# A two-layer decoder: the probabilities of the relative cross-attention cut into pieces of 125, 94, 94, 94 columns

### What does this kernel compute?

```python
sim = einsum('bihd,bjhd->bhij', q, k) * SCALE + einsum('bihd,ijd->bhij', q, rel_k[dist]) * SCALE
attn = softmax(sim)                                    # 77 text columns
out = einsum('bhij,bjhd->bihd', attn, v) + einsum('bhij,ijd->bihd', attn, rel_v[dist])
out = out + stream(Wk_ip, Wv_ip, ctx_i) * (tanh(alpha) + 1.0)   # 16 image columns
out = out + stream(Wk_ap, Wv_ap, ctx_a) * (tanh(beta) + 1.0)    # 282 audio columns
return out.reshape(b, nq, INNER) @ Wo + bo
```

### Which lines change?

The cuts of the 407 columns move from 128, 256 and 384 to 125, 219 and 313, so that the first piece ends where the audio columns begin, and the audio is in three equal pieces of 94. The transposes, the products and the value loads follow these cuts. Per sequence there are five value loads (77, 16, 94, 94, 94 rows) in place of six (77, 16, 3, 128, 128, 23 rows).

```diff
-    CHUNKS = [(at, min(P, PW - at)) for at in range(0, PW, P)]
+    PIECE = AUD // 3
+    CHUNKS = [(0, AUD_AT)] + [(AUD_AT + i * PIECE, PIECE) for i in range(3)]
     NCH = len(CHUNKS)
-    REST = CHUNKS[-1][1]
...
-                first = P - AUD_AT
                 if piece == 0:
                     sp.dma_start(to[0:TEXT, 0, :], store["v_text"][t:t + TEXT, :]).then_inc(done, 16)
                     sp.dma_start(to[IMG_AT:AUD_AT, 0, :], store["v_image"][b * IMG:(b + 1) * IMG, :]).then_inc(done, 16)
-                    sp.dma_start(to[AUD_AT:P, 0, :], store["v_audio"][au:au + first, :]).then_inc(done, 16)
-                elif piece < NCH - 1:
-                    at = au + first + (piece - 1) * P
-                    sp.dma_start(to[:, piece, :], store["v_audio"][at:at + P, :]).then_inc(done, 16)
                 else:
-                    sp.dma_start(to[0:REST, piece, :], store["v_audio"][au + AUD - REST:au + AUD, :]).then_inc(done, 16)
+                    at = au + (piece - 1) * PIECE
+                    sp.dma_start(to[0:PIECE, piece, :], store["v_audio"][at:at + PIECE, :]).then_inc(done, 16)
...
-                    pe.wait_ge(v_loaded[b % 2], 16 * 6 * (b // 2 + 1))
+                    pe.wait_ge(v_loaded[b % 2], 16 * 5 * (b // 2 + 1))
```

### Where does the old version spend its time?

How to read it: one execution, slowest core, us unless ns; L and a number is a source line. 1 busy time by engine, 2 the same in 40 slices (tenths; PEclk the granted TensorE clock), 3 DMA queues, 4 the chain that set the end, 5 groups by cost and what they waited for, 6 DMA issues and landing times. The chain is left out here.

```text
span 2326.6 us, 47128 instructions
## 1 busy us (share of the span) xinstructions
PE 2078.4 (89%) x15092; PEld 1652.5 (71%) x15092; DVE 1481.7 (64%) x5658; ACT 1087.4 (47%) x3626; POOL 856.9 (37%) x1392
## 2 busy tenths in 40 slices
PE   4999999999799999999688799967888888888698
PEld 3767767676588888888588699955666666665587
DVE  2888988887456665566577566635666666666522
ACT  1555555554233333333333266645555555555243
POOL 2444444443222222222011133325656565556222
PEclk9999999999799999999799899978999999999899
DMA  9423223222300001000000000035555555554200
GB/s 244 158 100 126 94 94 126 86 100 84 92 28 28 29 25 31 29 28 23 1 2 2 1 1 1 2 99 138 140 138 139 140 137 139 138 138 128 85 15 19
DMA packets 205153, 181.73 MB, mean 78 GB/s; under 512 B 139884, under 2 KB 181692, under 8 KB 204908
## 3 DMA queue, kind: packets, MB, share of 16 engines
q1 hardware_dynamic: 200556, 172.58, 25.3%
q10 hardware_dynamic: 4352, 6.15, 0.9%
HBM read 94.43 MB, written 76.02 MB: 73 GB/s over the span
## 5 line engine op out<-in xcount | busy, mean ns | idle before, releaser
L2320 POOL TENSOR_SCALAR l1xa_probs<-l1xa_probs,l1xa_inverse,l1xa_gain 112x282 f32<-112x282 f32 (+2 forms) x768 | 346.3, 467 | 260.5 <-DVE l1xa_inverse L2247 260.4
L1419 DVE TENSOR_REDUCE l0xa_neg_max<-l0xa_ps_s 112x1 f32<-112x375 f32 x256 | 139.8, 546 | 201.6 <-PE l0xa_ps_s L1274 201.5
L1376 ACT ACTIVATE l0xa_probs<-l0xa_ps_s,l0xa_neg_max 112x375 f32<-112x375 f32 x256 | 146.9, 574 | 254.9 <-DVE l0xa_neg_max L1419 253.0
L2254 DVE COPY l1xa_probsT<-l1xa_ps_r 128x448 f32<-128x448 f32 x256 | 148.9, 613 | 115.6 <-PE l1xa_ps_r L2094 111.6
L1274 PE MATMUL l0xa_ps_s<-l0xa_kT,l0xa_q_head 128*112 128x375 f32 x512 | 215.5, 503 | 4.2 <-POOL l0xa_kT L1507 3.2
L2094 PE MATMUL l1xa_ps_r<-all_ident,l1xa_probs 112*128 112x112 f32 (+1 forms) x1024 | 141.7, 296 | 71.6 <-issue 70.7
L1053 DVE MATCH_REPLACE8 l0sa_left<-l0sa_top,l0sa_left 112x112 f32<-112x112 f32 x768 | 190.6, 260 | 0.3 <-issue 0.2
L2186 ACT ACTIVATE l1xa_probs<-l1xa_ps_s,l1xa_neg_max 112x282 f32<-112x282 f32 (+1 forms) x512 | 190.6, 381 | 0.0
L2094 PEld LDWEIGHTS l1xa_ps_r<-all_ident,l1xa_probs 112*128 112x128 f32 (+1 forms) x1024 | 113.1, 149 | 93.3 <-issue 78.5
L2186 ACT ACTIVATE l1xa_probs<-l1xa_text,l1xa_neg_max 112x77 f32<-112x77 f32 x256 | 91.7, 358 | 187.6 <-DVE l1xa_neg_max L2239 187.6
L1291 PE MATMUL l0xa_ps_o<-l0xa_v_one,l0xa_probsT 125*112 125x17 f32 x1536 | 175.0, 240 | 1.3
(11 more groups left out here) (259 smaller groups left out, 4652.6 us busy)
## 6 DMA issues: line engine op xcount, KB each, us to landing
scratch_k<-l0sa_keys SPq DMA_DIRECT2D x32, 750.0 KB, 4.3
l1xa_kT<-scratch_k SPq DMA_DIRECT2D x64, 375.0 KB, 4.5
l1xa_v<-scratch_v_audio SPq DMA_DIRECT2D x32, 512.0 KB
scratch_v_audio<-l0sa_values SPq DMA_DIRECT2D x32, 504.0 KB
scratch_rel<-l1xa_rel SPq DMA_DIRECT2D x32, 444.5 KB, 5.4
l1xa_skew<-scratch_rel SPq DMA_DIRECT2D x32, 269.5 KB, 3.1
scratch_spread<-l1xa_probs SPq DMA_DIRECT2D x64, 134.8 KB, 4.2
l0xa_context<-in_ctxT ACTq DMA_DIRECT2D x16, 375.0 KB, 3.2
```

What stands on the lines that cost most here:

```text
L1376: nc.scalar.activation(probs[:, h % 2, :], ps_s[h % 2][:S, 0:CTX], ACT.Exp, bias=neg_max[:, h % 2:h % 2 + 1]).then_inc(probs_ready, 1)
L2254: nc.vector.tensor_copy(probsT[:, n % TURNED, h].rearrange("p t s -> p (t s)"), bank(("turn", n, h))[:, 0:NCH * S]).then_inc(taken_dve, 1)
L2320: last = nc.gpsimd.tensor_scalar(at, at, inverse[:, n % 2, j, h:h + 1], gain[:, j:j + 1], ALU.mult, ALU.mult)
```

### How fast was the old version?

| what | value |
|---|---|
| median of 3 runs | 2315.19 us |
| the profiled execution's own time | 2328.35 us |
| its span | 2326.6 us |
| TensorE (PE) busy | 2078.4 us (89%) |
| VectorE (DVE) busy | 1481.7 us (64%) |
| ScalarE (ACT) busy | 1087.4 us (47%) |
| GpSimd (POOL) busy | 856.9 us (37%) |
| SyncE's DMA queue | 172.58 MB, 25.3% of 16 engines |
| cross-attention, 1900 to 2000 us: PE, DVE, ACT, POOL busy | 85.98, 63.24, 57.97, 58.61 us |
| the same stretch: granted TensorE clock, DMA share, rate | 0.95, 0.51, 135 GB/s |

### What did the forecast say?

In the relative cross-attention TensorE waits in places for SyncE's DRAM round trip. Added waits of 5 and 9 us, less about 4 of slack, make 10 us a sequence, 150 us over 15: 2465 us, range 2390 to 2540.

### Did it help?

Slower: a run takes 10.4% more time than it did.

The changed kernel takes 2555.9 us (median of 4 runs, 2552.73 to 2557.81), the kernel before 2312.82 us in the same comparison: ratio 1.1042, 95% interval 1.102 to 1.1065, 243 us more. That is above the range of the prediction (2390 to 2540 us), in the direction that it gave.

What follows compares the result with a forecast made beforehand.

Steps and rivals of the forecast that it cites:

- That 94 rows go over two engines: Audio value loads on the SyncE queue: 94 is 2 x 47, so each new load uses two DMA engines of 16.
- The rate: Each 94-row value load: 376 KB at 2 x 27 GB/s, about 7.1 us, three a sequence, 21 us.
- The wait in the quad with one piece: Spread store to band load, 4.5 us before: 7 us of values ahead on two engines adds about 5 us.
- The wait in the quad with two pieces: Spread store to band load, 5.4 us before: some 9 us more, with 14 us ahead instead of about 3.5.
- The slack: SyncE queue, per sequence: about 4 us taken off the 14 us of added waits, leaving 10 us.
- Fifteen sequences: Whole relative cross-attention: 10 us a sequence over 15 sequences give 150 us.
- On the engines the change moves nothing: Relative cross-attention: four transposes and four products per head as before, with the same moving columns.
- The prediction's other side: Value loads: 94 rows spread evenly, the 23-row tail goes, about 1.5 us a sequence, 2293 us; chance of faster 0.04.

### Why was the prediction wrong in size?

The forecast was 2465 us, with a range of 2390 to 2540, and 2555.9 us was measured against 2312.82 before.

**The main cause.** Each value load of 94 rows goes at what two of the 16 DMA engines give, 51 to 53 GB/s, and the store and load of the band, which every quad (four heads) needs before its transposes, stand behind it. With the loads cut into 80 and 14 rows and all else as in the change, the kernel took 2296.84 us instead of 2555.9; with pieces of 96, 96 and 90 rows 2295.88 us; with the old cuts but 94- and 34-row loads 2578.96 us. So the loads carry all of the loss, 259 us, and hide a gain of 18 us that the new cuts have once their loads are fast (2314.71 to 2296.84).

**That 94 rows go over two engines.** The prediction drew this from a 103-row store and a 23-row load, both primes and both at a share of 0.06, and from 94 being 2 x 47. It was right: the share is 0.13 while the loads run. The Trainium skill, DMA: Bandwidth & Descriptors, section "Why a DMA increments its semaphore by 16 and not by 1", states the rule as the largest number up to 16 that divides the outermost sizes of both sides; by that rule 96 and 80 rows take 16 engines and 90 take 15, and the two fast runs (2295.88 and 2296.84 us) agree.

**The rate.** 376 KB (385,024 bytes) at 2 x 27 GB/s, 7.1 us: the windows show 51 to 53 GB/s, 7.3 to 7.5 us. Right.

**The wait in the quad with one piece.** Forecast 5 us more, measured 5.6 in the mean of 15 sequences (6.19 to 11.74 us from band load to band load). Right but for 0.6 us.

**The wait in the quad with two pieces.** Forecast 9 us more, measured 9.7 us (9.76 to 19.43 us). Right but for 0.7 us.

**The slack, the step that failed.** The prediction took about 4 us a sequence off as slack, with no row behind the figure. The other two quads gave back only 1.1 us (0.50 and 0.62), so the sum was 14.1 us a sequence and not 10. In the trace of the kernel before, SyncE does wait for an engine at two places of a sequence, after it has issued the keys: here from 1832.70 to the spread store at 1834.75, and from 1840.99 to 1842.97.

```profile
1831.88 0.82 SPq L1968 DMA_DIRECT2D l1xa_kT<-scratch_k  x1
...
1840.50 0.49 SPq L1968 DMA_DIRECT2D l1xa_kT<-scratch_k  x1
1842.97 0.32 SPq L1992 DMA_DIRECT2D scratch_rel<-l1xa_rel  x1
```

In this sequence they are 4.0 us, but in the mean of 15 only 2.7 (1.75 and 0.94). In the changed kernel both are gone (0.05 and 0.11 us), so this slack was used; the first of them lies in the quad with two pieces, whose 9.7 us are net of it. But most of it went into SyncE's own issues in that quad: behind two loads on two engines the keys took 2.07 us to issue instead of 0.41, and the spread store 1.88 instead of 0.57, 3.0 us together. Where only the first audio piece was one 94-row load, the kernel took 2402.4 us, 106 us over the run without such loads; there the slack did not help either, for another reason: TensorE waits for the band, then works at a lower granted clock (16 transposes in 3.38 us instead of 2.01), and hands the relative scores to SyncE later, so SyncE's wait for them grew from 2.71 to 3.75 us. The mean granted clock over 1900 to 2000 us was 0.95 before and 0.83 in the changed kernel.

**Fifteen sequences.** The prediction left out the first sequence, whose three loads stand ahead of the first band load; it came 12.5 us later.

Of the 93 us between the 150 forecast and the 243 measured, the slack is 43 us (15 x 2.9), the two waits 18 us (15 x 1.2) and the first sequence 12.5 us. About 5 us lie behind the last band load, and the last 14 us are the distance of the profiled executions from the medians, which no trace explains.

**"On the engines the change moves nothing".** Wrong, though covered up. The value products of a quad (32 matmul records) took 2.20 us before and 1.76 us after, at full clock in both; over 64 quads that is 28 us of TensorE. The 23-row load is gone too: with the loads split into 80 and 14 rows the quad with two pieces went from 9.76 us to 7.95 us from band load to band load, in the mean of 15. How the 18 us of gain divide between the two was not told apart. The prediction's other side, 2293 us if 94 rows spread evenly, had only the second of them; the run that did spread them took 2296.84 us, so that the number fits is in part luck.

### What carries over to other kernels?

Count the rows of a DMA before you move a cut: the cut that suits the columns (3 x 94) can be one that puts a transfer on two engines, and pieces of 96, 96 and 90 rows took 260 us less (2295.88 instead of 2555.9). A DMA share that stays near 1/16 or 2/16 for microseconds in narrow windows is the sign to look for, and what it costs is read from the small transfer that stands behind it, here a 135 KB store that another engine's work waits for. And a wait of the queue on an engine is slack only if that engine doesn't itself wait for the queue, and only if the queue's own issues don't become slower by the change.

### What did the runs show of the hardware that was not expected?

The value products of one quad, TensorE's timeline: first the kernel before, then the run with the new cuts and split loads.

```profile
1803.62 2.20 PE L2112 MATMUL l1xa_ps_o<-l1xa_probsT,l1xa_v 128*64 128x112 f32 x32
```

```profile
1805.77 1.76 PE L2109 MATMUL l1xa_ps_o<-l1xa_probsT,l1xa_v 125*64 125x112 f32 x32
```

The number of products, their moving columns and the total of rows are the same; what differs is that 8 of the 32 records had 23 rows. The run with the old cuts and slow loads had 2.20 us as well, and every run with the new cuts 1.76 or 1.77, so the cuts decide it, 0.44 us a quad. Windows over the value products alone, in the kernel before, show where it goes; columns are length, busy time of PE and of PEld (weight loads), granted clock, DMA share, GB/s.

```profile
1804.20:1804.34 0.14, 0.14 (x6) 0.00 (x0) 1.00 0.92 107
1804.34:1804.54 0.20, 0.20 (x6) 0.19 (x4) 1.00 0.36 105
1804.54:1804.68 0.14, 0.14 (x4) 0.00 (x0) 1.00 0.48 193
```

The four weight loads in the middle are those of 23 rows. Ahead of them no weights are loaded for 0.14 us, and behind them for 0.14 us again; with the same pause ahead of the second pair of heads' 23 rows (1805.26 to 1805.40) that is 0.42 of the 0.44 us. The run with the new cuts has no such pause (its weight loads take 1.55 us in all, without a gap). The Trainium skill, TensorEngine Tiling (Array Packing), section "Key Properties", says that changing the tiling mode drains TensorE, and its section on available configurations has tiles of 32 rows beside those of 128. If 23 rows are put in a tile of 32, each pair of heads switches the mode on the way in and out, and the pauses lie at these switches; that they are mode switches no run shows.
